# Attention and routed experts on one core: an own bank for projections in quads 8 to 15, the product with V in two parts, best experts by groups of batches

## The chip, the cores and the metric

One core of one Trainium2 chip runs the kernel. The metric is device microseconds of one execution; lower is better. Three runs of the kernel before gave 468.51, 470.33 and 470.53 us, a median of 470.33.

## What is computed

The input x is 8 batches of 512 tokens with 128 channels. The reference normalises x and adds two results to it:

```python
xn = layernorm(x)                               # over the 128 channels
q, k = rope(xn @ Wq), rope(xn @ Wk)             # 16 heads of 8 channels
attn = softmax(where(causal, q @ k.T / 8**0.5, -inf))
a = (attn @ (xn @ Wv)) @ Wo
logits = relu(xn @ rw1 + rb1) @ rw2 + rb2       # router, 8 experts
vals, ids = top_k(logits, 2); probs = softmax(vals)
# token t goes to its two experts, at most 512 rows each, in token order
f = sum_k probs_k * (relu(xn @ ew1[e] + eb1[e]) @ ew2[e] + eb2[e])
out = x + a + f
```

## The kernel before, in words

Work goes by *quads*: four heads of one batch, g = 4b + j, 32 of them. A quad has ten *units* u; n = 10g + u is the clock by which every engine's program is written out, and the order on each engine is fixed by these numbers. Engines meet through semaphores alone.

**TensorE** (`body`, L1391). Unit u first makes second scores (`scores_b`, L1269): keys by queries, in bf16 parts, with the turned row maxima as two further rows, 512 columns into a bank of a ring. The ring is banks 3 and 4, in quads 8 to 15 (`UNSHARED`, L82) banks 3, 4, 6 and 7, from quad 29 on 3, 4 and 6 (`ring`, L248). Then come, in this order: at u = 2 the turned maximum of the next quad (`turn_max`, L1263), row scores of the quad two ahead (`scores_a`, L1241, eleven of them over the units by `A_AT`, the last, a = 10, at u = 9, in banks 0 to 2), at u = 4 one projection (`project`, `project_v` or `project_o`), the side work `side(n)` (L1352), and at u = 8 (`WEIGH`) the product of the quad before with V (`weigh_v`, L1289, line L1300): for each of four key tiles kt four heads side by side, over 512, 384, 256 and 128 queries, 16 products in fp32. The profile's rows call it L1300; below it is *the blob*. Turned maxima, projections and the blob all go to bank 5, `bank_o`. So before the blob TensorE waits for what reads the projection: `rope_mul`, `v_copied` or `res_added` (L1422 to L1430), and before the next turned maximum for the eviction of the blob (`o_copied`, L1399).

**ScalarE** (`body`, L1111) takes the exponential of each unit (L1121) and its own part of the side work: it copies the turned maximum (`copy_max`), swaps halves of a projection (`swap`, L1023, two copies), and at u = 9, behind that unit's exponential, evicts the blob (`evict_o`, L1050).

**VectorE** (`body`, L772) takes the row maxima (`rowmax`, L619: L632 with a mask for one head, L634 for several), negates them at the end of a quad (`negate`, L636), multiplies the projection in the bank by the cosines (`ropes`, L578, line L583), splits into bf16 parts, and adds the output projection (`finish_add`, L657).

**POOL** masks the probabilities (L944) except in quads 8 to 14 and 29 to 31, where TensorE adds the mask (`MASKED_BY_PE`), widens V (`augment`), and scatters the tokens' rows to expert slots by 64 indirect DMAs (`scatter`, L905), spread over n from `SCATTER_FROM` to `SCATTER_TO` (74 to 151).

**SyncE** issues most DMAs in its own order, among them each quad's Q and K rows, the turned maxima (L312) and the experts' rows (`load_rows`, L353).

**Side work.** The router of batch r begins at n = `ROUTER_AT[r]` (2, 11, ... 47 for batches 2 to 7) and uses banks 6 and 7; its logits are kept at +9 (`KEEP`), so `ROUTED` is 57, and the normalisation of batch r + 1 stands on VectorE at +2 (`moments`) and +5. VectorE's `routing(n)` (L731) then finds the two best experts of all 4096 tokens: `best_of`, `rank_best`, `mark_best` for k = 0 in units 58, 59, 60 and for k = 1 in 61, 62, 63, each operation over 256 columns (32 token tiles by 8 experts) and each waiting for the one before (`step`, L500). Behind them: ScalarE's exponential of the gap (64), the counts on TensorE (65, L1377 and L1378), weights (65, 66), sums (67, 68), places (69), and ranks, firsts and slots for k = 0 (70, 71, 72) and k = 1 (73, 74, 75). Experts begin at n = 167, 182, ... 273 (`EXPERT_AT`) in banks 6 and 7.

## Time and profile before

| | |
|---|---|
| median of three runs | 470.33 us |
| the profiled execution | 470.58 us |
| its span | 468.8 us |
| busy: TensorE, VectorE, ScalarE, POOL | 431.4 (92%), 358.0 (76%), 285.2 (61%), 243.2 (52%) us |
| mean granted clock of TensorE | 0.967 of 2.4 GHz |
| the blob (L1300) | 77.4 us, 992 records |
| second scores (L1281), row scores (L1252, L1256) | 124.8; 91.0 and 37.8 us |
| exponentials (L1121), row maxima (L632, L634) | 183.4; 157.3 and 64.6 us |

Rows name engines as PE (TensorE; PEld its weight loads), DVE (VectorE), ACT (ScalarE), POOL and SP (SyncE). A busy share of PE includes the time in which a product leaves the array, so a full PE row doesn't mean that columns stream all the time. PEclk is the granted clock: 1.00 is 2.4 GHz, 0.50 is 1.2 GHz, and a value between is a mean over both. "[0.63 <-DVE rope L583]" behind a row is idle time of that engine just ahead of it and who ended it. fp32 products stand as two records each.

### The profile page before, as it was taken

The numbers are of one execution on the slowest core, as the hardware profiler recorded it, in microseconds if no ns is written. First come the engines' busy times: TensorE is split into PE (matmuls) and PEld (weight loads), VectorE is DVE, ScalarE is ACT, GpSimd is POOL, SyncE is SP. The second block draws the span as 40 slices with busy tenths as digits, with TensorE's granted clock in tenths as the row PEclk, the third lists the DMA queues.
The fourth block names the chain that finished last, engine by engine and source line by source line (L and its number), as shares of the span: only waits on it lengthen the run. The fifth ranks groups of instructions, "written<-read, shape, count | busy, mean of one in ns | idle before, by whom it ended". The sixth has DMA issues, their size and how long they took to land.

```text
span 468.8 us, 9364 instructions
## 1 busy us (share of the span) xinstructions
PE 431.4 (92%) x3137; PEld 237.5 (51%) x3137; DVE 358.0 (76%) x1024; ACT 285.2 (61%) x553; POOL 243.2 (52%) x388
## 2 busy tenths in 40 slices
PE   6989899999987799999998999999899999999987
PEld 2534445454443334555454456746374655566545
DVE  5888988668589868997998769676978767677735
ACT  1435777668673446766775678466746465566583
POOL 6113554334441458777878336583928384555700
PEclk9899999999996769999999899999989999999999
DMA  7352763612231323484455237554636572633367
GB/s 219 110 134 51 205 176 90 198 57 76 73 97 63 115 69 101 136 213 140 123 158 154 64 101 196 141 114 128 145 112 121 159 171 77 145 86 87 72 165 222
DMA packets 63593, 59.34 MB, mean 127 GB/s; under 512 B 10370, under 2 KB 52022, under 8 KB 63546
## 3 DMA queue, kind: packets, MB, share of 16 engines
q1 hardware_dynamic: 55696, 54.99, 41.1%
q0 software_dynamic: 6656, 3.38, 5.7%
q10 hardware_dynamic: 1194, 0.38, 0.4%
q8 instruction: 25, 0.41, 0.4%
q14 instruction: 22, 0.18, 0.1%
HBM read 34.57 MB, written 26.90 MB: 131 GB/s over the span
## 4 chain that ended last, share of the span: by engine, by line
PE 63%; DVE 17%; ACT 9%; issue 8%; POOL 1%; DMA 1%; ACTq 0%; POOLq 0%; DVEq 0%
PE bank L1300 15%; PE bank L1281 10%; PE bank L1347 6%; PE bank L1252 6%; PE bank L1212 5%; DVE bank L632 4%; PE bank L1256 3%; PE bank L1339 3%; PE bank L1234 3%; ACT probs L1121 2%; PE bank L1261 2%; DVE rmax L634 2%; ACT rope L1030 1%; ACT rope L1031 1%; PE bank L1219 1%
## 5 line engine op out<-in xcount | busy, mean ns | idle before, releaser
L1121 ACT ACTIVATE probs<-bank 128x512 f32<-128x512 f32 x320 | 183.4, 603 | 118.9 <-PE bank L1281 91.3
L632 DVE CUSTOM_DVE_ANT_0 bank<-bank,wide_mask 128x512 f32<-128x512 f32 (+1 forms) x256 | 157.3, 639 | 68.9 <-PE bank L1252 67.9
L944 POOL TENSOR_SCALAR_AFFINE_SELECT probs<-probs 128x256 f32<-128x256 f32 (+1 forms) x220 | 89.3, 508 | 139.6 <-ACT probs L1121 138.6
L1281 PE MATMUL bank<-Q,K 74*128 74x512 bf16 (+3 forms) x512 | 124.8, 306 | 5.6 <-ACT probs L1121 4.3
L1252 PE MATMUL bank<-K,Q 72*128 72x512 bf16 (+1 forms) x256 | 91.0, 361 | 6.4 <-DVE rmax L632 3.1
L1300 PE MATMUL bank<-probs,vaug 128*32 128x512 f32 (+1 forms) x992 | 77.4, 455 | 3.4 <-DVE rope L583 2.5
L1281 PEld LDWEIGHTS bank<-Q,K 74*128 74x128 bf16 x512 | 47.2, 100 | 62.4 <-issue 26.7
L914 POOL DMA_INDIRECT slot_rows<-xrow,slot x64 | 65.4, 1021 | 19.0 <-issue 17.8
L634 DVE TENSOR_REDUCE rmax<-bank 128x2 f32<-128x512 f32 (+1 forms) x96 | 64.6, 688 | 9.3 <-PE bank L1261 8.9
L931 POOL DMA_INDIRECT ffn_rows<-eo,back x32 | 50.8, 1589 | 10.7 <-issue 10.7
L1300 PEld LDWEIGHTS bank<-probs,vaug 128*32 128x32 f32 x992 | 30.0, 113 | 50.6 <-issue 39.1
L1252 PEld LDWEIGHTS bank<-K,Q 72*128 72x128 bf16 x256 | 25.1, 99 | 33.6 <-issue 9.4
L1256 PE MATMUL bank<-K,Q 72*128 72x256 bf16 (+1 forms) x256 | 37.8, 251 | 3.4 <-DVE rmax L634 2.0
L632 DVE DVE_READ_ACCUMULATOR2_ANT rmax<- 128x1 f32 x256 | 36.2, 141 | 0.0
L1347 PE MATMUL bank<-w2s,hid 128*128 128x128 f32 x256 | 35.0, 281 | 0.8 <-ACT hid L1075 0.8
L1347 PEld LDWEIGHTS bank<-w2s,hid 128*128 128x128 f32 x256 | 33.7, 196 | 2.9 <-ACT hid L1075 1.8
L1212 PE MATMUL bank<-xnT,w1s 128*128 128x512 f32 x64 | 32.8, 598 | 2.4 <-ACT xnT L1010 2.4
L1339 PE MATMUL bank<-lgT,w1s 128*128 128x512 f32 x64 | 32.8, 593 | 0.5 <-ACT lgT L1069 0.5
L1016 ACT ACTIVATE hid<-bank,biases 128x512 f32<-128x512 f32 x32 | 22.1, 689 | 14.2 <-PE bank L1212 13.9
L1261 PE MATMUL bank<-maskb,identb 128*128 128x256 bf16 (+1 forms) x96 | 30.4, 317 | 0.0
L1075 ACT ACTIVATE hid<-bank,biases 128x512 f32<-128x512 f32 x32 | 22.2, 695 | 10.4 <-PE bank L1339 10.3
L1256 PEld LDWEIGHTS bank<-K,Q 72*128 72x128 bf16 x256 | 18.6, 99 | 15.3 <-DVE rmax L634 2.8
(159 smaller groups left out, 506.6 us busy)
## 6 DMA issues: line engine op xcount, KB each, us to landing
Q<-q_dram SPq DMA_DIRECT2D x31, 288.0 KB
K<-k_dram SPq DMA_DIRECT2D x93, 96.0 KB
o_dram<-osb SPq DMA_DIRECT2D x28, 256.0 KB
q_dram<-parts SPq DMA_DIRECT2D x8, 384.0 KB
k_dram<-parts SPq DMA_DIRECT2D x24, 128.0 KB
ffn_rows<-w2s SPq DMA_DIRECT2D x9, 256.0 KB, 3.6
slot_rows<-w2s SPq DMA_DIRECT2D x8, 264.0 KB, 4.2
dsp<-slot_rows SPq DMA_DIRECT2D x8, 264.0 KB, 3.8
```

The source lines that it names most:

```text
L632: v.tensor_tensor_reduce(cells, cells, wide_mask[:, S - keys:S], 1.0, -BIG, ALU.add, ALU.max, found).then_inc(s["rowmax_done"], 1)
L634: v.tensor_reduce(found, cells.rearrange("p (h n) -> p h n", n=keys), AXX, ALU.max).then_inc(s["rowmax_done"], 1)
L914: p.indirect_dma_start(slot_rows, bass.IndirectOffsetOnAxis(ap=slot[:, k, t:t + 1], axis=0), xrow[:, t, :], None, bounds_check=E * CAP - 1 ...
L931: p.indirect_dma_start(ffn_rows, bass.IndirectOffsetOnAxis(ap=back[:, i, t:t + 1], axis=0), eo[:, t * C:(t + 1) * C], None, bounds_check=N ...
L944: p.affine_select(out=tile, in_=tile, compare_op=ALU.is_ge, fill=0.0, base=0, pattern=[[0, tiles], [1, P]], channel_multiplier=-1).then_in ...
L1121: a.activation(probs[:, j % 2, u * 512:(u + 1) * 512], b_banks[n][:], ACT.Exp, scale=SCALE).then_inc(s["exp_done"], 1)
L1212: t.matmul(bank[:], w1r[:, h * P:(h + 1) * P], xnT[:, r * S:(r + 1) * S], start=True, stop=True).then_inc(s["hid_ready"], 1)
L1252: t.matmul(bank[:, 0:keys], Q[0:MROW, j, heads[0], qt * P:(qt + 1) * P], K[0:MROW, j, heads[0], 0:keys], start=True, stop=True).then_inc(s ...
L1256: t.matmul(bank[:, i * keys:(i + 1) * keys], Q[0:MROW, j, h, qt * P:(qt + 1) * P], K[0:MROW, j, h, 0:keys], start=(i == 0), stop=False, sk ...
L1281: ins = t.matmul(b_banks[n][:, c:c + w], K[0:BROWS, j, h, kt * P:(kt + 1) * P], Q[0:BROWS, j, h, kt * P:S], start=(i == 0 or not masked), ...
L1300: ins = t.matmul(bank_o[VW * h:VW * h + VW, kt * P:S], vaug[:, j, kt, h, :], probs[:, j % 2, at:at + w], start=(kt == 0), stop=(kt == TS - ...
L1347: ins = t.matmul(bank_proj[:, k * P:(k + 1) * P], hid[:, h, k * P:(k + 1) * P], w2s[:, i, h, :], start=(h == 0), stop=(h == HJ - 1))
```

## The change

- **Bank.** In quads 8 to 15 bank 7 (`bank_misc`) leaves the ring of second scores, which keeps banks 3, 4 and 6, and takes the turned maxima, the projections and the output projection (`bank_side`). Bank 5 then holds only the blob. The waits ahead of the blob on what reads the projection are left out there; new ones stand ahead of the turned maximum (`side_free`), and one ahead of the first expert's turn.
- **Blob.** In quads 4 to 30 `weigh_v` does key tiles 0 and 1 at u = 8 and tiles 2 and 3 at u = 9, behind that unit's scores, row scores and side work (`weigh_at`). Quads 1 to 3 keep u = 8, quad 31 keeps u = 6. The eviction stays at u = 9.
- **Routing.** The best experts are found for batches 0 to 3, 4 and 5, and 6 and 7 apart (`GROUPS`), in units 22 to 24, 40 to 42 and 58 to 60, over 128, 64 and 64 columns. Everything behind it stands three units earlier, and the scatter runs over n from 71 to 149.

```diff
-    TURN_MAX, PROJECT, WEIGH, EVICT_O = 2, 4, 8, 9
+
+    GROUPS = [(0, 4), (4, 6), (6, 8)]
+    GROUP_AT = [ROUTER_AT[last - 1] + KEEP + 1 for _, last in GROUPS]
+    TURN_MAX, PROJECT, EVICT_O = 2, 4, 9
 
     SCATTERS = [(k, t) for k in range(2) for t in range(NT)]
-    SCATTER_FROM, SCATTER_TO = ROUTED + 17, EXPERT_AT[0] - 16
+    SCATTER_FROM, SCATTER_TO = ROUTED + 14, EXPERT_AT[0] - 18
...
+
+    def weigh_at(g, kt):
+
+
+        if g == QUADS * B - 1:
+            return 6
+        return (8, 8, 9, 9)[kt] if g in range(QUADS, QUADS * B - 1) else 8
...
         def ring(g):
             if g in UNSHARED:
-                return (3, 4, 6, 7)
+                return (3, 4, 6)
             return (3, 4, 6) if g > LAST_EXPERT else (3, 4)
+
+
+        def bank_side(g):
+            return bank_misc if g in UNSHARED else bank_o
...
+            def group_of(i):
+
+
+                first, last = GROUPS[i]
+                return slice(first * TS, last * TS), slice(first * TS * E, last * TS * E), (last - first) * TS
+
+            def best_of(k, i):
+
+                tiles, cols, many = group_of(i)
                 if k == 0:
-                    dve.wait_ge(s["route_loaded"], 16 * 4)
-                    dve.wait_ge(s["lg_kept"], B)
+                    if i == 0:
+                        dve.wait_ge(s["route_loaded"], 16 * 4)
+                    dve.wait_ge(s["lg_kept"], GROUPS[i][1])
                 cur = (logits, others)[k]
-                step(v.tensor_reduce(top[k][:], grid(cur[:]), AXX, ALU.max))
-                step(v.tensor_tensor(grid(equal[:]), grid(cur[:]), wide(top[k][:], NT), ALU.is_equal))
...
+                step(v.tensor_reduce(top[k][:, tiles], grid(cur[:, cols]), AXX, ALU.max))
+                step(v.tensor_tensor(grid(equal[:, cols]), grid(cur[:, cols]), wide(top[k][:, tiles], many), ALU.is_equal))
...
+                step(v.tensor_tensor(grid(ranked[:, cols]), grid(equal[:, cols]), per_expert(erow[:, 0:E], many), ALU.mult))
+                step(v.tensor_reduce(top[2][:, tiles], grid(ranked[:, cols]), AXX, ALU.max))
+
+            def mark_best(k, i):
+
+                tiles, cols, many = group_of(i)
+                step(v.tensor_tensor(grid(hot[k][:, cols]), grid(ranked[:, cols]), wide(top[2][:, tiles], many), ALU.is_equal))
                 if k == 0:
-                    step(v.scalar_tensor_tensor(out=others[:], in0=hot[0][:], scalar=-BIG, in1=logits[:], op0=ALU.mult, op1=ALU.add))
+                    step(v.scalar_tensor_tensor(out=others[:, cols], in0=hot[0][:, cols], scalar=-BIG, in1=logits[:, cols], op0=ALU.mult, op1=ALU.add))
                 else:
-                    v.tensor_tensor(gap[:], top[1][:], top[0][:], ALU.subtract).then_inc(s["gap_ready"], 1)
-                    v.tensor_tensor(picked[:], hot[0][:], hot[1][:], ALU.add).then_inc(s["picked_ready"], 1)
+                    v.tensor_tensor(gap[:, tiles], top[1][:, tiles], top[0][:, tiles], ALU.subtract).then_inc(s["gap_ready"], 1)
+                    v.tensor_tensor(picked[:, cols], hot[0][:, cols], hot[1][:, cols], ALU.add).then_inc(s["picked_ready"], 1)
...
+                v.tensor_tensor(r, (bank_misc if b == B - 2 else bank_side(QUADS * (b + 1) + 3))[:], r, ALU.add).then_inc(s["res_added"], 1)
...
+                for i, start in enumerate(GROUP_AT):
+                    if n == start:
+                        best_of(0, i)
+                        rank_best(0, i)
+                    if n == start + 1:
+                        mark_best(0, i)
+                        best_of(1, i)
+                    if n == start + 2:
+                        rank_best(1, i)
+                        mark_best(1, i)
                 for k in range(2):
-                    if n == ROUTED + 1 + 3 * k:
-                        best_of(k)
-                    if n == ROUTED + 2 + 3 * k:
-                        rank_best(k)
-                    if n == ROUTED + 3 + 3 * k:
-                        mark_best(k)
-                    if n == ROUTED + 8 + k:
+                    if n == ROUTED + 5 + k:
                         route_weights(k)
-                    if n == ROUTED + 10 + k:
+                    if n == ROUTED + 7 + k:
                         sum_places(k)
-                    if n == ROUTED + 13 + 3 * k:
+                    if n == ROUTED + 10 + 3 * k:
                         route_ranks(k)
-                    if n == ROUTED + 14 + 3 * k:
+                    if n == ROUTED + 11 + 3 * k:
                         route_firsts(k)
-                    if n == ROUTED + 15 + 3 * k:
+                    if n == ROUTED + 12 + 3 * k:
                         route_slots(k)
-                if n == ROUTED + 12:
+                if n == ROUTED + 9:
                     route_places()
...
+                                ropes(prep, j, bank_side(QUADS * b + j))
...
-                if n == ROUTED + 7:
-                    act.wait_ge(s["gap_ready"], 1)
+                if n == ROUTED + 4:
+                    act.wait_ge(s["gap_ready"], len(GROUPS))
                     a.activation(small[0][:], gap[:], ACT.Exp).then_inc(s["gap_exp"], 1)
                     act.wait_ge(s["route_loaded"], 16 * 4)
                     a.copy(xrow[:, :, TOKEN], small[7][:]).then_inc(s["rows_ready"], 16)
-                if n == ROUTED + 9:
+                if n == ROUTED + 6:
...
+                t.matmul(bank_side(g - 1)[0:32, 0:P], negs[:, j % 2].rearrange("p k m -> p (k m)"), identb[:], start=True, stop=True).then_inc(s["mt_ready"], 1)
...
+                bank = bank_misc if b == B - 2 else bank_side(QUADS * (b + 1) + 3)
...
-                if n == ROUTED + 8:
+                if n == ROUTED + 5:
                     pe.wait_ge(s["route_loaded"], 16 * 4)
-                    pe.wait_ge(s["picked_ready"], 1)
+                    pe.wait_ge(s["picked_ready"], len(GROUPS))
...
                         if e == 0:
                             pe.wait_ge(s["exp_done"], NU * (UNSHARED[-1] + 1))
+                            pe.wait_ge(s["res_added"], (UNSHARED[-1] + 1) // QUADS - 1)
                         expert_turn(e)
...
+            def side_free(b, j):
+
+
+                if QUADS * b + j == UNSHARED[0]:
+                    pe.wait_ge(s["counts_copied"], 1)
+                    pe.wait_ge(s["hid_relu"], HJ * B)
+                elif j == 0:
+                    pe.wait_ge(s["res_added"], b - 1)
+                elif j < 3:
+                    pe.wait_ge(s["rope_mul"], 2 * prepared(b) + j)
+                else:
+                    pe.wait_ge(s["v_copied"], b + 2)
...
                         if u == TURN_MAX + (g == 0):
-                            at_least(pe, s["o_copied"], g - 1)
+                            if g in UNSHARED:
+                                side_free(b, j)
+                            else:
+                                at_least(pe, s["o_copied"], g - 1)
...
-                                project(prep, j, bank_o)
+                                project(prep, j, bank_side(g))
                             if j == 2 and not last:
-                                project_v(b + 1, bank_o)
+                                project_v(b + 1, bank_side(g))
                             if j == 3 and b > 0 and not last:
                                 project_o(b - 1)
...
-                        if u == (6 if last and j == 3 else WEIGH) and g > 0:
+                        if u == weigh_at(g, 0) and g > 0 and g not in UNSHARED:
                             if prep is not None and j < 2:
                                 pe.wait_ge(s["rope_mul"], 2 * prep + j + 1)
                             if j == 2 and not last:
                                 pe.wait_ge(s["v_copied"], b + 2)
                             if j == 3 and b > 0 and not last:
                                 pe.wait_ge(s["res_added"], b)
-                            for kt in range(TS):
+                        for kt in range(TS):
+                            if g > 0 and u == weigh_at(g, kt):
                                 weigh_v(*earlier((b, j)), kt)
```

## Rows read from the trace of the kernel before

**Rows 1.** Stretches: quads 4, 6, 7, 9 and 12; columns by header line.
```profile
core 0: us, PE busy (x) PEld busy (x) DVE busy (x) ACT busy (x) POOL busy (x), PEclk, DMA share, GB/s
106.50:122.50 16.00, 15.92 (x102) 7.63 (x102) 11.23 (x38) 11.47 (x22) 6.56 (x14) 1.00 0.21 65
136.30:155.60 19.30, 15.06 (x83) 6.77 (x81) 16.47 (x50) 8.25 (x20) 4.18 (x11) 0.73 0.26 80
155.60:172.30 16.70, 13.68 (x80) 5.59 (x78) 12.40 (x37) 6.29 (x13) 8.43 (x15) 0.69 0.30 93
182.70:193.40 10.70, 9.79 (x82) 5.12 (x81) 9.93 (x27) 8.20 (x18) 8.78 (x11) 1.00 0.38 110
213.40:223.60 10.20, 9.48 (x82) 5.12 (x81) 8.26 (x24) 7.22 (x15) 7.78 (x8) 1.00 0.46 136
```

**Rows 2.** Stretches: two within quads 6 and 7, quads 8-15, quads 16-28.
```profile
136.30:147.10 10.80, 6.59 (x35) 3.71 (x34) 10.42 (x29) 4.68 (x12) 2.80 (x7) 0.87 0.47 143
155.60:161.30 5.70, 3.98 (x28) 2.27 (x25) 5.42 (x17) 3.58 (x8) 2.84 (x7) 1.00 0.58 175
172.30:254.30 82.00, 76.96 (x656) 42.13 (x654) 71.42 (x196) 57.74 (x116) 64.74 (x72) 1.00 0.51 146
254.30:436.70 182.40, 172.92 (x1295) 105.92 (x1295) 136.73 (x365) 112.53 (x216) 102.53 (x181) 0.98 0.49 122
```

**Rows 3.** Waits within 172 to 254 us: us in total, times, longest.
```profile
PEld bank L1267 <- ACT osb L1057: 3.2, 7, 0.7
PE bank L1300 <- DVE rope L583: 2.5, 4, 0.6
...
PE bank L1300 <- DVE res L660: 0.3, 1, 0.3
```

**Rows 4.** Timeline, weight loads of the blob of quad 10: start, us, idle before.
```profile
200.00 0.16 PEld L1300 LDWEIGHTS bank<-probs,vaug 128*32 128x32 f32 x8 [0.18 <-issue]
...
201.53 0.56 PEld L1300 LDWEIGHTS bank<-probs,vaug 128*32 128x32 f32 x12 [0.19 <-issue]
202.29 0.11 PEld L1281 LDWEIGHTS bank<-Q,K 74*128 74x128 bf16 x2 [0.20 <-issue]
```

**Rows 5.** Timeline, TensorE, quad 22: the turned maximum.
```profile
341.05 0.22 PE L1267 MATMUL bank<-identb,negs 128*32 128x128 bf16 x1 [1.66 <-DVE negs L644]
```

**Rows 6.** Timeline, VectorE, quad 6: three operations of the routing.
```profile
140.52 0.41 DVE L519 TENSOR_REDUCE top<-picked 128x32 f32<-128x256 f32 x1
140.96 0.43 DVE L520 TENSOR_TENSOR totals<-picked,top 128x256 f32<-128x256 f32 x1
...
144.59 0.19 DVE L534 TENSOR_TENSOR gap<-top 128x32 f32<-128x32 f32 x1
```

**Rows 7.** Timeline, VectorE, quads 2 and 4: row maxima after idle time.
```profile
83.36 0.57 DVE L632 CUSTOM_DVE_ANT_0 bank<-bank,wide_mask 128x384 f32<-128x384 f32 x1 [1.24 <-PE bank L1252]
89.72 0.70 DVE L632 CUSTOM_DVE_ANT_0 bank<-bank,wide_mask 128x512 f32<-128x512 f32 x1 [2.21 <-PE bank L1252]
...
109.44 0.69 DVE L634 TENSOR_REDUCE rmax<-bank 128x2 f32<-128x512 f32 x1 [0.45 <-PE bank L1261]
110.96 0.69 DVE L634 TENSOR_REDUCE rmax<-bank 128x4 f32<-128x512 f32 x1 [0.83 <-PE bank L1261]
```

**Rows 8.** Timeline, TensorE, quads 6 and 7: two of its idle times.
```profile
145.27 1.19 PE L1377 MATMUL bank<-picked,eo 128*128 128x256 f32 x2 [1.08 <-DVE picked L535]
...
161.65 0.61 PE L1256 MATMUL bank<-K,Q 72*128 72x256 bf16 x2 [0.84 <-DVE rmax L634]
```

**Rows 9.** The scatter's line on POOL, and SyncE's first load of expert rows.
```profile
L914 POOL DMA_INDIRECT slot_rows<-xrow,slot x64: 969/974/1392, 161.9 to 252.9; - x64
its engine sat idle before it (us, times) until:
  issue: 17.8, 63
...
258.93 0.42 SPq L360 DMA_DIRECT2D dsp<-slot_rows  x1
```

More of the change, by code:

```diff
@@ L791, in body @@
                             if j < 2 and a == PROJECT + 2 + late:
-                                ropes(prep, j, bank_o)
+                                ropes(prep, j, bank_side(QUADS * b + j))
                             if j < 2 and a == PROJECT + 3 + late and b not in POOL_TURNS:
@@ L1063, in copy_max @@
                 at_least(act, m_loaded[(j + 2) % 4], 16 * b + (16 if j > 1 else 0))
-                a.copy(negm[:, j % 2, :], bank_o[0:32, 0:P]).then_inc(s["negm_ready"], 1)
+                a.copy(negm[:, j % 2, :], bank_side(g - 1)[0:32, 0:P]).then_inc(s["negm_ready"], 1)
             def turn_rows(e):
@@ L1128, in body @@
                             if u == PROJECT + 1 + (n < NU):
-                                swap(prep, j, bank_o)
+                                swap(prep, j, bank_side(g))
                         if prep is not None and j in (1, 2):
@@ L1135, in body @@
                         if j == 2 and u == PROJECT + 1 and not last:
-                            copy_v(b + 1, bank_o)
+                            copy_v(b + 1, bank_side(g))
                         if g == 0 and u < 2:
@@ L1317, in project_o @@
                     pe.wait_ge(s["eh_relu"], HJ * E)
-                bank = bank_misc if b == B - 2 else bank_o
+                bank = bank_misc if b == B - 2 else bank_side(QUADS * (b + 1) + 3)
                 for i in range(TS):
```

10 lines of the change are left out of this document (2 added, 8 removed).

## The prediction

> **What bounds the kernel now.** I read the page's shares first (the table above), then stretches of ten units each, one for each group of four heads (a "quad"; unit u = 0 to 9, n = 10 x quad + u), then idle times in order of time. TensorE busy 92% and VectorE 76% hide three regimes. In quad 4 [rows 1] and in quads 16 to 28 together [rows 2] TensorE is nearly full (15.92 of 16.00 us, 172.92 of 182.40) and VectorE has some 3 to 5 us to spare in a quad. In quads 6 and 7 VectorE sets the pace: it is busy 10.42 of 10.80 us and 5.42 of 5.70 in the two stretches cut out there, with TensorE at 6.59 and 3.98 [rows 2]. Half clock follows each of them: a mean granted clock of 0.73 over 19.3 us and of 0.69 over 16.7 us [rows 1] is 2 x 0.27 x 19.3 = 10.4 and 2 x 0.31 x 16.7 = 10.4 us at 1.2 GHz. Quads 8 to 15 take 82.0 us, 10.25 each; TensorE is busy 76.96 of them and VectorE 71.42 [rows 2], more in a quad with ropes' totals (9.93 of 10.70 in quad 9), less in quad 12 (8.26 of 10.20) [rows 1].
>
> The profiled execution took 470.58 us around its span of 468.8; the median of the runs is 470.33. I sum against 470.58 and let the 0.25 us between them be.
>
> **Part 1: own bank in quads 8 to 15.** Today the product with V (the blob) waits until the projection has left bank_o. TensorE stands 2.5 us in four places for the rope product and 0.3 us for the added rows [rows 3]. All of it is on TensorE's path and all of it goes: bank 7 now holds what they wait for. The turned maxima wait on the eviction (3.2 us of weight-load idle, seven times [rows 3]), but the negated maxima that they need as well come just ahead of it, so that this wait passes to them; by itself it is worth nothing. The price is a ring of three banks for second scores, not four. ScalarE is busy 7.22 of 10.20 us in quad 12 [rows 1]; a unit takes some 1.0 us, the exponential 0.6, and a swap of 1.2 us delays one by about a unit, which three banks still cover: 0, and at most 1 us in each of the four quads that swap. `side_free` adds waits ahead of the turned maximum, with the rest of unit 2 behind them; each asks for something that ended half a quad before, so 0. TensorE's idle caps the gain: 82.0 - 76.96 = 5.0 us.
>
> **Part 2: the blob cut in two** (quads 4 to 30, 27 of them: key tiles 0 and 1 at u = 8, tiles 2 and 3 at u = 9). The blob begins at 200.00, its tile 2 at 201.53, and the next product at 202.29 [rows 4]. Tiles 0 and 1 are 896 columns in 1.53 us, so the 384 of tiles 2 and 3 should take 0.66; they take 0.76: 0.10 us is lost on the way out. The way in shows a weight-load idle of 0.18 with nothing to wait for, of which I count 0.12. One more pair of edges then costs 0.22 us in a quad, 27 x 0.22 = +5.9 where TensorE is the limit. The Trainium skill's TensorEngine Tiling (Array Packing) speaks against this part: changing the tiling mode drains TensorE. The rows of the blob agree with it; by that rule alone the part can only cost.
>
> What comes back: the row maximum a = 10 runs between the halves, so VectorE gets it 0.76 us earlier, and with it the negated maxima. TensorE waits for these at the turned maximum up to 1.66 us [rows 5], 2.9 us in three places in quads 16 to 30, and the eviction ends 0.6 us sooner against the blob, as one exponential less stands before it, which frees the ring of two. I take -3.2 for the 19 shared quads (4 to 7, 16 to 30) against 19 x 0.22 = +4.2: +1.0. In quads 8 to 15 the cut costs 8 x 0.22 = +1.8 and gives about 0.3 before each of eight turned maxima, -2.4: -0.6. With the 2.8 of part 1, quads 8 to 15 give -3.4. Ends: +1.8 (drains, nothing returned) and -5.0.
>
> **Part 3: best experts by groups.** An operation on 256 columns takes 0.42 us and on 32 columns 0.19; the next dependent one starts 0.03 to 0.04 us after its end [rows 6]. On a line through both, 128 columns take 0.29 and 64 take 0.22 (estimates). Today 12 wide operations and a narrow one make 12 x 0.46 + 0.19 = 5.7 us in units 58 to 63. The first group makes 12 x 0.33 + 0.17 = 4.1, the second and third 12 x 0.26 + 0.17 = 3.3 each: 10.7 in all, 5.0 us more VectorE work. The Trainium skill's VectorE: DVE Perf Modes (its section on the TRN2 errata) tells of a fixed cost for each instruction and advises large tiles; the two durations agree with a fixed cost. Taken by itself it makes this part a loss of up to those 5.0 us.
>
> What decides is where the operations fall. Group 1 runs in quad 2, units 22 to 24, where VectorE has had no pause and does the moments too. Of its 4.1 us the idle of 1.24 at 83.36 takes part [rows 7]; of the 2.9 left, TensorE's three banks of row scores hide about one unit, 1.1, and the idle of 2.21 behind the blob swallows VectorE's lag but not TensorE's: +1.8. Group 2 runs in quad 4, units 40 to 42, with idles of 0.45 and 0.83 inside [rows 7]; of 3.3 - 1.3 = 2.0 us the later idle of that quad (16.00 - 11.23 = 4.8 in all [rows 1]) takes most: +0.4. Together +2.2. Ends: 0 (all hidden) and +4.9 (7.4 us less the three idles).
>
> In quads 5 to 7 VectorE gets 5.7 - 3.3 = 2.4 us less to do, and it is the pace there: -2.4. The counts (TensorE stood 1.08 us before them [rows 8]), ranks and slots come three units earlier but as dense as now: the two quads hold 28.87 us of VectorE work [rows 1] where two of quads 8 to 15 hold 17.86, so routing has 11.0 us in units 60 to 75, 0.69 a unit; after, 9.1 in units 60 to 72, 0.70. So TensorE is starved as now, for a shorter time. I expect the first half-clock stretch to stay and the second, which stands behind the ranks (idle of 0.84 us at 161.65 [rows 8]), to shrink or go: 6 us less at half clock, 3.0 us of stream. Quads 5 to 7 give -5.4. Ends: 0 and -9.0, as 28.87 - 1.9 = 27.0 us of VectorE work is the floor of two quads that take 36.0.
>
> POOL scatters 64 times 0.97 us plus 0.31 between them [rows 9], without a pause in quads 8 to 14. It starts three units earlier, with two more scatters in quad 7, worth 2.6 us. If quads 8 to 15 shrink by 3.4 it ends 0.8 us later against quad 16, and its last scatter ended 5.1 us before SyncE issued the load of the expert rows at 258.93 [rows 9]: 0. The new wait before the first expert's turn asks for rows added a quad earlier: 0.
>
> **Sum:** -3.4 (quads 8 to 15) + 1.0 (cut elsewhere) + 2.2 (early groups) - 5.4 (quads 5 to 7) = -5.6: 470.6 - 5.6 = **465.0 us**.
>
> **Rivals.**
> - *Full clock in quads 6 and 7.* The unbroken run of full VectorE has 2.4 us less to do and TensorE's wait for the counts may vanish; against it stands the same density. Then the two quads go to their floor: 470.6 - 3.4 + 1.0 + 2.2 - 9.0 = 461.4. Chance 0.17.
> - *VectorE stays the pace and stalls only move.* Row maxima take the place of the rope waits in quads with totals (9.93 of 10.70 us speaks for it) and both half-clock stretches stay. Only the two waits in quads like 12 are won, -1.2: 470.6 - 1.2 - 2.4 + 2.2 + 1.0 = 470.2. This is also the case of a change that doesn't do what it says: the wait goes and nothing starts earlier. Chance 0.22.
> - *The drains decide (slower).* Place: the new edges of the blob in 27 quads, at 0.22 us, nothing returned, and the clock as now: 470.6 - 2.8 - 2.4 + 2.2 + 5.9 = 473.5. Net of what the cut returns, it decides from 0.16 us lost in a quad. For it: TensorE is near full in quads 16 to 28. Against: VectorE stands 2.21 us behind the blob [rows 7], so somebody waits for its end today. Chance 0.13.
> - *Expert rows late.* POOL ends over 5 us later against quad 16, and the first expert waits. It needs quads 8 to 15 shorter by nearly 8, beyond their cap unless POOL slows: about 468. Chance 0.04.
>
> The forecast has 0.44.
>
> **The numbers.** 0.5% is 2.35 us, about what a measurement of this kernel can tell from no change: faster is below 468.0, slower above 472.7. Faster: the forecast and the full clock, with a part of the second and of the last rival, 0.67. Slower: the drains and a little of the early groups' upper end, 0.15. Same: 0.18. For eight in ten I reach down past the full clock to the cap of quads 8 to 15, and leave a little below, 458.5; and up through the second rival to the lower half of the drains, 472.0.
>
> **What would show it.** Right: no idle before the blob on the rope product in quads 8, 9, 12 and 13; quads 8 to 15 in 78.6 us; quads 6 and 7 near 31 us rather than 36.0 with less half clock; quads 2 and 4 together 2 us longer; the blob in parts of about 1.6 and 0.8 us. Wrong: quads 16 to 28 longer by over 2 us (drains), half clock in quad 2 or 4, second scores that wait for exponentials in quads 8 to 15, or two full stretches of half clock in quads 6 and 7.

## The result and the profile after

The changed kernel takes **464.06 us** (median of 4 runs, 462.57 to 464.87) against 470.43 us of the kernel before in the same comparison: a ratio of 0.987 (95% interval 0.983 to 0.991). The forecast was 465.0 us in a range of 458.5 to 472.0. The profiled execution took 464.22 us around a span of 462.5; that of before, 468.8. So the two traces differ by 6.3 us, and that is what the stretches add up to.

The same stretches as in [rows 1, 2], cut at the first exponential of a quad: quad 2, quads 6 and 7, quads 8 to 15, quads 16 to 28 (columns as in [rows 1]):

```profile
76.00:93.70 17.70, 16.91 (x112) 9.08 (x113) 14.94 (x54) 10.98 (x23) 5.40 (x13) 0.90 0.54 148
139.00:154.20 15.20, 12.12 (x82) 6.74 (x80) 14.24 (x47) 8.57 (x20) 3.96 (x10) 0.89 0.33 102
154.20:169.80 15.60, 12.57 (x79) 6.05 (x77) 12.94 (x40) 6.36 (x13) 10.25 (x17) 0.78 0.36 100
169.80:248.80 79.00, 77.95 (x655) 40.49 (x654) 71.68 (x194) 58.54 (x115) 62.56 (x66) 1.00 0.54 151
248.80:430.80 182.00, 173.39 (x1295) 101.76 (x1293) 137.69 (x364) 114.22 (x216) 103.50 (x185) 0.99 0.50 123
```

Quads 6 and 7 fall from 36.0 to 30.8 us. The granted clock in them is 0.89 and 0.78 where it was 0.73 and 0.69, so 2 x 0.11 x 15.2 + 2 x 0.22 x 15.6 = 10.2 us pass at 1.2 GHz instead of 20.8, worked in the same way. Quads 8 to 15 fall from 82.0 to 79.0 with the clock full in both. Quad 2 rises from 16.0 to 17.7. Quads 16 to 28 look unchanged (182.4 and 182.0), and that is a sum of two things of opposite sign, as the experiments show. Quads 4 and 5 together take 0.2 more, quads 29 to 31 give 0.5, and what stands ahead of quad 0 takes 0.8 more (it varies between 43.4 and 45.2 us from one trace to the next).

The waits in quads 8 to 15 (us in total, times, longest), to set against [rows 3]:

```profile
ACT osb L1085 <- PE bank L1328: 3.9, 9, 0.4
PEld bank L1309 <- ACT probs L1149: 3.0, 6, 0.6
...
DVE rope L607 <- ACT rope L1059: 1.8, 4, 0.5
...
PEld bank L1262 <- ACT negm L1092: 1.1, 4, 0.4
DVE oT L679 <- DMA rbc<-r_dram: 0.8, 2, 0.4
```

The blob (L1328 now) no longer waits for the rope product or for the added rows: no such line is left. TensorE's own idle there was 82.0 - 76.96 = 5.0 us and is 79.00 - 77.95 = 1.05. The blob's weight loads in quad 11, to set against [rows 4]:

```profile
205.78 0.16 PEld L1328 LDWEIGHTS bank<-probs,vaug 128*32 128x32 f32 x8 [0.27 <-issue]
...
207.43 0.11 PEld L1309 LDWEIGHTS bank<-Q,K 74*128 74x128 bf16 x2 [0.62 <-issue]
...
208.08 0.59 PEld L1328 LDWEIGHTS bank<-probs,vaug 128*32 128x32 f32 x16 [0.32 <-issue]
208.87 0.10 PEld L1309 LDWEIGHTS bank<-Q,K 74*128 74x128 bf16 x1 [0.20 <-issue]
```

It is cut: 1.65 us, a unit of other work, then 0.79 (expected: about 1.6 and 0.8). The new group operations on 128 columns in quad 2, VectorE's timeline, to set against [rows 6, 7]:

```profile
80.80 0.29 DVE L541 TENSOR_REDUCE top<-within 128x16 f32<-128x128 f32 x1
81.12 0.29 DVE L542 TENSOR_TENSOR totals<-within,top 128x128 f32<-128x128 f32 x1
81.45 0.29 DVE L548 TENSOR_TENSOR before<-totals,erow 128x128 f32<-128x128 f32 x1
```

0.29 us each at a pitch of 0.33: the estimate on the line through 32 and 256 columns holds. This also agrees with the Trainium skill's VectorE: DVE Perf Modes (the section on the TRN2 errata), by which each instruction pays a fixed cost: half the columns cost 0.29 and not 0.21 us.

One line is new, and the prediction had put it at nothing. The first expert's turn (L1355) in quad 16, with what SyncE waits for:

```profile
256.08 0.63 PE L1355 MATMUL bank<-ident,dsp 128*128 128x128 f32 x4 [1.91 <-DMA dsp<-slot_rows]
```

```profile
SPq L374 <- DMA slot_rows<-xrow,slot: 1.0, 1, 1.0
```

```profile
248.24 0.97 POOL L942 DMA_INDIRECT slot_rows<-xrow,slot  x1 [0.30 <-issue]
```

```profile
253.17 0.39 SPq L374 DMA_DIRECT2D dsp<-slot_rows  x1
```

The last scatter's issue ends at 249.21, and SyncE is released 4.0 us later (3.3 to 4.5 in the seven traces in which this load waits for the scatter). TensorE then stands 1.9 us for the expert rows. Against [rows 9] this says that the slack of before was not the 5.1 us between the last scatter's end and the load: it was 5.1 less some 4.0 of landing, about 1.1. The Trainium skill's DMA: Bandwidth & Descriptors (Anatomy of one DMA — SWDGE (gpsimd) path) has a fixed part of about 2.0 us for setup and completion; the 4.0 us here is twice that, and the measurement decides.

### The profile page after: what moved, and what is told of

Read it like the earlier page. It is cut to its first block, busy times and chain, and to the rows that moved or that the text cites. A ratio compares the mean times of both kernels' runs of the same rounds, so it can differ in the third digit from the quotient of the medians.

```text
span 462.5 us, 9383 instructions
## 1 busy us (share of the span) xinstructions
PE 431.4 (93%) x3137; PEld 232.0 (50%) x3137; DVE 362.6 (78%) x1050; ACT 288.6 (62%) x553; POOL 242.3 (52%) x388
## 4 chain that ended last, share of the span: by engine, by line
PE 54%; DVE 13%; POOL 13%; issue 11%; ACT 5%; DMA 3%; SPq 0%; POOLq 0%; DVEq 0%; ACTq 0%
POOL slot_rows L942 11%; PE bank L1328 11%; PE bank L1309 8%; PE bank L1375 6%; PE bank L1280 5%; PE bank L1240 5%; PE bank L1367 5%; PE bank L1284 3%; DVE bank L656 2%; ACT probs L1149 2%; PE bank L1247 2%; PE bank L1289 2%; DMA res<-in_L_attn_x_dram 1%; PE bank L1262 1%; DMA slot_rows<-xrow,slot 1%
## 5 line engine op out<-in xcount | busy, mean ns | idle before, releaser
L1149 ACT ACTIVATE probs<-bank 128x512 f32<-128x512 f32 x320 | 182.9, 600 | 93.8 <-PE bank L1309 74.6
L972 POOL TENSOR_SCALAR_AFFINE_SELECT probs<-probs 128x256 f32<-128x256 f32 (+1 forms) x220 | 87.4, 505 | 131.8 <-ACT probs L1149 131.0
L1309 PE MATMUL bank<-Q,K 74*128 74x512 bf16 (+3 forms) x512 | 123.5, 303 | 3.4 <-ACT probs L1149 2.7
L1328 PE MATMUL bank<-probs,vaug 128*32 128x512 f32 (+1 forms) x992 | 81.6, 451 | 0.7 <-DVE res L684 0.7
L942 POOL DMA_INDIRECT slot_rows<-xrow,slot x64 | 66.7, 1042 | 18.8 <-issue 18.8
L1328 PEld LDWEIGHTS bank<-probs,vaug 128*32 128x32 f32 x992 | 26.7, 110 | 45.8 <-issue 37.2
L1280 PEld LDWEIGHTS bank<-K,Q 72*128 72x128 bf16 x256 | 24.9, 98 | 27.8 <-issue 7.3
L1240 PE MATMUL bank<-xnT,w1s 128*128 128x512 f32 x64 | 33.9, 616 | 2.4 <-ACT xnT L1038 2.4
L1375 PE MATMUL bank<-w2s,hid 128*128 128x128 f32 x256 | 34.0, 275 | 0.8 <-ACT hid L1103 0.8
L1375 PEld LDWEIGHTS bank<-w2s,hid 128*128 128x128 f32 x256 | 32.7, 192 | 2.9 <-ACT hid L1103 1.8
L1085 ACT COPY osb<-bank 128x512 f32<-128x512 f32 x31 | 18.2, 586 | 12.9 <-PE bank L1328 12.1
```

Of the source, the lines that this page charges most:

```text
L942: p.indirect_dma_start(slot_rows, bass.IndirectOffsetOnAxis(ap=slot[:, k, t:t + 1], axis=0), xrow[:, t, :], None, bounds_check=E * CAP - 1 ...
L972: p.affine_select(out=tile, in_=tile, compare_op=ALU.is_ge, fill=0.0, base=0, pattern=[[0, tiles], [1, P]], channel_multiplier=-1).then_in ...
L1149: a.activation(probs[:, j % 2, u * 512:(u + 1) * 512], b_banks[n][:], ACT.Exp, scale=SCALE).then_inc(s["exp_done"], 1)
L1240: t.matmul(bank[:], w1r[:, h * P:(h + 1) * P], xnT[:, r * S:(r + 1) * S], start=True, stop=True).then_inc(s["hid_ready"], 1)
L1280: t.matmul(bank[:, 0:keys], Q[0:MROW, j, heads[0], qt * P:(qt + 1) * P], K[0:MROW, j, heads[0], 0:keys], start=True, stop=True).then_inc(s ...
L1309: ins = t.matmul(b_banks[n][:, c:c + w], K[0:BROWS, j, h, kt * P:(kt + 1) * P], Q[0:BROWS, j, h, kt * P:S], start=(i == 0 or not masked), ...
```

## The experiments

The theory: each part is worth what its stages show (own bank -2.8; cut -0.6 in quads 8 to 15 and +1.0 elsewhere; groups +2.2 early, -5.4 in quads 5 to 7). Rivals: the groups carry all and the rest is noise; the cut only costs; half clock moves about and makes the parts inseparable. For each kernel I read the length of the stretches, between first exponentials, beside its time. The stretches come from one trace of each kernel and the medians from all its runs; the two need not agree (bank_only's trace is its fastest run, 466.4 us, against a median of 469.3). In brackets, the time in a stretch at 1.2 GHz by the record of the clock (worked from the rounded means it comes out up to 0.3 us higher). Each ratio is against runs of before on the same chip, whose medians were 469.8 to 470.4.

| kernel | quad 2 | quads 5-7 | quads 8-15 | quads 16-28 | median us (runs) | ratio [95%] |
|---|---|---|---|---|---|---|
| before | 16.0 | 49.8 (20.5) | 82.0 | 182.4 (6.8) | 470.4 | |
| after | 17.7 (3.4) | 45.2 (10.2) | 79.0 | 182.0 (3.4) | 464.1 (4) | 0.987 [0.983, 0.991] |
| bank_only | 16.0 | 49.4 (17.1) | 81.6 (3.4) | 179.7 (3.4) | 469.3 (12) | 1.000 [0.997, 1.003] |
| cut_only | 16.0 | 48.4 (13.7) | 81.1 | 183.5 (3.4) | 469.6 (12) | 0.998 [0.995, 1.001] |
| groups_only | 17.7 (3.4) | 44.4 (13.7) | 83.0 | 185.2 (10.2) | 470.1 (12) | 0.998 [0.995, 1.001] |
| no_cut | 17.8 | 45.5 (13.7) | 79.5 | 181.0 (3.4) | 466.2 (12) | 0.993 [0.990, 0.996] |
| ring3 | 17.7 (3.4) | 48.2 (13.7) | 82.0 | 180.8 (3.4) | 469.6 (12) | 0.999 [0.996, 1.002] |
| half_first | 17.8 | 44.9 (10.2) | 79.2 | 184.3 (6.8) | 467.1 (6) | 0.990 [0.985, 0.995] |
| late_group | 16.0 | 45.6 (10.2) | 78.8 | 182.1 (3.4) | 464.4 (6) | 0.985 [0.981, 0.990] |
| one_group | 16.0 | 48.6 (17.1) | 78.8 | 181.4 (3.4) | 465.8 (6) | 0.987 [0.982, 0.993] |
| late_no_cut | 17.7 (3.4) | 44.5 (13.7) | 79.8 | 180.5 (3.4) | 465.5 (10) | 0.990 [0.987, 0.994] |
| own_cuts | 16.0 | 45.1 (10.2) | 79.0 | 179.9 (3.4) | 460.0 (6) | 0.983 [0.978, 0.988] |
| picked_cuts | 16.0 | 44.5 (10.2) | 79.5 | 181.1 (3.4) | 461.4 (6) | 0.981 [0.977, 0.985] |
| after_again | 17.8 | 44.7 (10.2) | 78.9 | 182.9 (6.8) | 464.2 (6) | 0.990 [0.985, 0.994] |

What a stretch of half clock costs can be read off pairs: quad 3 takes 15.24 us in most traces and 16.82 where 3.4 us of half clock fall in it (cut_only, late_group). A stretch of 3.4 us costs about 1.7 us (half of it), and its place differs between two runs of one program: in the first trace of after one is in quad 2, in the second (after_again) none. So I compare stretches of full clock with each other, or take off half the bracket. That price holds where TensorE is the limit. In quads 5 to 7 it is lower: *ring3* and before have the same program there and take 48.2 us with 13.7 at half clock and 49.8 with 20.5, so 6.8 us of half clock cost 1.6 and not 3.4. One program's traces also differ there by up to 0.9 us at equal half clock (45.2 in after, 44.7 in after_again, 45.6 in late_group).

**One part at a time.** From the changed kernel, two parts each are taken back:

```diff
 bank_only: all 256 columns in one group, steps of routing back at their units, and
-        return (8, 8, 9, 9)[kt] if g in range(QUADS, QUADS * B - 1) else 8
+        return 8
 cut_only: one group as above, own bank and its waits taken out:
-            return bank_misc if g in UNSHARED else bank_o
+            return bank_o
-                return (3, 4, 6)
+                return (3, 4, 6, 7)
 groups_only: both lines of bank_only's and cut_only's, groups as in after
```

> Part 1 alone: the own bank, a ring of three and side_free; the blob whole at u = 8, routing as before. Theory (the waits before the blob go, VectorE has just room for it): quads 8 to 15 take 79.2 us rather than 82.0, all else as before, 467.6 us in all, and no idle before the blob on the rope product. Rival (VectorE stays the pace, stalls only move to the row maxima): 8 to 15 take 80.8 or more, 469.2 us. Rival (a ring of three holds TensorE up at the swaps): over 82 us, with idle of TensorE before L1309 on exponentials in quads 8, 9, 12 and 13.

> Part 2 alone: the blob in two parts in quads 4 to 30; banks, waits and routing as before. Theory (0.22 us of drain for each cut, about as much returned): quads 8 to 15 take 81.4 us, quads 16 to 28 within 1 us of 182.4, 470.8 us in all. Rival (drains decide): quads 16 to 28 at 185 us, 475 us in all. Rival (the cut is what wins in quads 8 to 15, as the last row maximum runs between the halves): quads 8 to 15 at 80 us or less, 468 us.

> Part 3 alone: best experts by groups and all behind it three units earlier; banks and blob as before. Theory (VectorE is the pace in quads 6 and 7, and row scores stall in quad 2): 467.2 us; quads 6 and 7 together 30.6 to 32 us rather than 36.0; quad 2 takes 17.8 us rather than 16.0 with TensorE waiting for row maxima there, whether or not its clock falls. Rival for quad 2 (only the half clock of 3.4 us costs something there and VectorE's 4 us are hidden): quad 2 takes 16.0 us if its clock doesn't fall, 17.7 if it does.

None of the three differs from before by more than its measurement can tell, though the three together give 6.4 us. The stages say in part why. *bank_only*: its 469.3 us in all and its 81.6 in quads 8 to 15 are the rival's figures, but 3.4 us of the stretch are at half clock in quad 15, so that it is 79.9 at full clock, -2.0. The idle before the blob on the rope product is gone, and quads 8, 9, 12 and 13 are 2.6 us shorter than before, which is what the theory said. *cut_only* has -0.8 in quads 8 to 15 (forecast -0.6) and pays elsewhere: quads 16 to 28 are 1.1 us longer with 3.4 us less at half clock. *groups_only* has -5.4 in quads 5 to 7 and +1.7 in quad 2, near the forecast (half clock and idle lie together in this quad 2, so this run doesn't tell them apart), and then gives it back: +1.0 in quads 8 to 15 and +2.7 in quads 16 to 28. VectorE's norm waits 3.1 us there for the spread reciprocals (DMA rbc), 1.6 in before; but it waits 3.2 in bank_only too, so that the cause of the +1.0 isn't shown. Of the +2.7, 2.5 stand in quad 16:

```profile
260.81 1.09 PE L1355 MATMUL bank<-ident,dsp 128*128 128x128 f32 x4 [2.74 <-DMA dsp<-slot_rows]
```

Here the turn stands 2.7 us for the expert rows and 6.8 us of half clock lie in this quad (16.9 us; 12.6 in picked_cuts, which waits 1.0 us and has none). The scatter isn't late here, as its last issue ends at 248.89. The load comes 7.3 us later, behind another transfer in SyncE's order, and lands 4.5 us after its issue, where the changed kernel's takes 2.8:

```profile
255.38 0.72 SPq L326 DMA_DIRECT2D Q<-negm  x1
256.15 0.42 SPq L374 DMA_DIRECT2D dsp<-slot_rows  x1
```

In cut_only the wait is 3.7 us and in bank_only 0.7, and there SyncE does wait for the last scatter: these parts shorten the quads beside the scatter and don't start it earlier, which is what the groups do. This is one way in which the parts help each other that their prices don't contain. It is worth 2 us at most (below), so that the larger part of what is missing between the single parts and the whole stays unexplained.

**Two parts, and the ring alone.** *no_cut* is the changed kernel with the blob whole; *ring3* the kernel before with one bank taken from its ring in quads 8 to 15 and put to no use.

```diff
 ring3, in before
-                return (3, 4, 6, 7)
+                return (3, 4, 6)
```

> The changed kernel with the blob whole at u = 8 everywhere (parts 1 and 3). Theory (the cut is worth about nothing in sum): 463.7 us, quads 8 to 15 at 79.2 to 79.6, quads 16 to 28 at 182.4. Rival (the cut brings the gain once the bank is free, as without it VectorE and ScalarE stand 2 us behind the whole blob): 466.5 us or more. Rival (drains): 460 us or less, with quads 17, 20, 23 and 26 at 13.7 us as before rather than the 14.5 of the changed kernel.

> The kernel before with a ring of three banks (3, 4 and 6) for second scores in quads 8 to 15, bank 7 unused there and nothing else changed: the price of the bank by itself. Theory (ScalarE keeps up with three): quads 8 to 15 within 0.4 us of 82.0, 470.4 us in all. Rival (the fourth bank carried ScalarE over the blob and the swaps): quads 8, 9, 12 and 13 longer by 0.5 us or more each, 472.5 us.

The bank and the groups together give 4.3 us, and the whole 2.1 more; the intervals of the two kernels touch. So the medians stand nearer to the rival (466.5 or more: the cut brings the gain). The stretches don't say so: outside quads 6 and 7, whose half clock differs, the cut takes 0.2 us more than it gives. *ring3* settles one term: quads 8 to 15 take 82.0 us with three banks as with four. The price of the fourth bank is 0, as forecast. By chance this trace has a half-clock stretch in quad 2 and there shows that half clock alone costs the same 1.7 us as the groups alone:

```profile
76.10:93.80 17.70, 16.91 (x113) 9.24 (x113) 11.94 (x41) 11.00 (x22) 5.51 (x13) 0.90 0.50 147
```

```profile
74.80:92.50 17.70, 15.53 (x112) 8.41 (x113) 15.26 (x54) 11.07 (x22) 6.16 (x13) 1.00 0.53 147
```

The first row is ring3 (no group, VectorE 11.94, clock 0.90), the second after_again (group 1, VectorE 15.26, clock 1.00). The changed kernel's own first trace has both and takes 17.70 as well: the two do not add up, since TensorE at half clock fills the time in which it would have waited.

**Where group 1 belongs.**

```diff
 late_group
-    GROUP_AT = [ROUTER_AT[last - 1] + KEEP + 1 for _, last in GROUPS]
+    GROUP_AT = [27, 40, 58]
 one_group
-    GROUPS = [(0, 4), (4, 6), (6, 8)]
+    GROUPS = [(0, 8)]
```

> The changed kernel with the first group in units 27 to 29 rather than 22 to 24, so behind the normalisation and into VectorE's idle of 2.2 us behind the blob of quad 2. Theory (what costs 1.7 us in quad 2 is row scores that stall behind moments and group together): quad 2 takes 16.0 to 16.5 us rather than 17.7, quad 3 unchanged, 462.8 us in all. Rival (4.1 us of VectorE work cost 1.7 us wherever they stand): quads 2 and 3 together stay at 32.9 us.

> The changed kernel with one group of all batches in units 58 to 60: the wide operations as before (5.7 us of VectorE work) but pressed into three units, and all behind them three units early as in the change. Nothing is left out. Theory (VectorE's amount of work is what counts in quads 5 to 7, its place in quad 2): quad 2 back to 16.0 us, quads 5 to 7 longer by 2.4 us than the 45.2 of the change, 464.8 us in all. Rival (the early start is the whole gain, the groups only move work): quads 5 to 7 at 45.2 us, 462.4 us in all. Rival (a denser VectorE starves TensorE for longer and the clock falls for longer): quads 5 to 7 at 49 us or more.

In units 27 to 29 the same operations cost nothing: quad 2 is back at 16.0 us with VectorE at 14.24 of them. Quads 2 and 3 together still take 32.8, the rival's figure, but that is the half clock in quad 3; *own_cuts* (below) has the first group in the same units and no half clock there, and takes 16.0 and 15.3. The early groups' +1.7 is thus a matter of units. The whole time doesn't follow: 464.4 us is no gain over the changed kernel. With one group the quads 5 to 7 are 3.4 us longer than after's (6.9 us more at half clock), between the 2.4 of the theory and the third rival's 49 us, and the rival by which the early start is the whole gain fell. That is what the groups buy there; it is paid partly by quad 2, so that the whole is only some 1.7 us behind, within what 6 runs can tell.

**What the cut costs behind quad 16.** Two traces with group 1 in units 27 to 29, blob whole and blob cut everywhere; quads 8 to 15 and 16 to 28 of each, whole first:

```profile
169.30:249.10 79.80, 76.23 (x651) 41.56 (x650) 70.89 (x196) 58.02 (x115) 63.03 (x69) 1.00 0.53 150
249.10:429.60 180.50, 171.95 (x1298) 104.47 (x1297) 136.35 (x364) 112.33 (x215) 102.15 (x182) 0.99 0.51 124
```

```profile
170.10:248.90 78.80, 77.82 (x655) 40.53 (x653) 71.69 (x194) 58.31 (x115) 62.34 (x66) 1.00 0.53 151
248.90:431.00 182.10, 173.38 (x1295) 101.82 (x1293) 137.14 (x364) 114.11 (x216) 103.41 (x185) 0.99 0.50 123
```

```diff
 late_no_cut: late_group, and
-        return (8, 8, 9, 9)[kt] if g in range(QUADS, QUADS * B - 1) else 8
+        return 8
```

> The kernel after with the first group in units 27 to 29 and the blob whole everywhere. Theory (the cut is worth something only beside early groups and the own bank: 0.5 us in quads 8 to 15, 0.3 in quad 4, 0.5 at the end, and costs 1.1 in quads 17 to 28): near 464.5 us, within 1 us of the same kernel with the cut (464.4), since what it gives and what it costs are about equal; quad 2 at 16.0 us, quads 8 to 15 at 79.5, quads 16 to 28 at 181. Rival (the cut carries 2 us of the gain, as 466.2 against 464.1 says): 466.

In quads 8 to 15 the cut makes TensorE busy 1.6 us more (0.20 a quad; 0.22 was forecast) and still shortens the stretch by 1.0. The Trainium skill's TensorEngine Tiling (Array Packing), under Key Properties, says that a change of tiling mode drains TensorE: the busy time agrees, and here the drain is more than paid. In quads 16 to 28 TensorE is busy 1.4 us more (2.1 in quads 17 to 28, 0.17 a quad), and the stretch is 1.6 us longer: nothing is returned. 0.5 of the 1.6 stand in quad 16, where late_group's expert turn waits 2.4 us for its rows and late_no_cut's doesn't, so that the cut's own cost is 1.1; after against no_cut gives 1.1 too. By the medians late_no_cut (465.5) lies between the theory's 464.5 and the rival's 466, and the pair doesn't settle what the cut is worth in all. The loss isn't spread evenly. With the cut, quads 17, 20, 23 and 26 are 0.5 to 0.9 us longer each (3.0 in sum), while 18, 21, 24 and 27 are 0.3 to 0.6 shorter (1.7 in sum). Quad 17 of the changed kernel in order of time:

```profile
272.20 0.60 ACT L1149 ACTIVATE probs<-bank 128x512 f32<-128x512 f32 x1
...
273.16 1.71 PE L1328 MATMUL bank<-probs,vaug 128*32 128x512 f32 x16
...
275.23 0.60 ACT L1149 ACTIVATE probs<-bank 128x512 f32<-128x512 f32 x1 [2.43 <-PE bank L1309]
275.25 1.05 PE L1375 MATMUL bank<-w2s,hid 128*128 128x128 f32 x8
...
276.23 0.86 PE L1328 MATMUL bank<-probs,vaug 128*32 128x256 f32 x16
...
277.16 0.59 ACT L1085 COPY osb<-bank 128x512 f32<-128x512 f32 x1 [1.33 <-PE bank L1328]
...
277.64 0.60 ACT L1149 ACTIVATE probs<-bank 128x512 f32<-128x512 f32 x1
```

and of own_cuts, where its blob is whole:

```profile
268.42 0.60 ACT L1149 ACTIVATE probs<-bank 128x512 f32<-128x512 f32 x1
...
269.37 2.36 PE L1328 MATMUL bank<-probs,vaug 128*32 128x512 f32 x32
...
272.10 0.60 ACT L1149 ACTIVATE probs<-bank 128x512 f32<-128x512 f32 x1 [3.08 <-PE bank L1309]
...
272.59 0.58 ACT L1085 COPY osb<-bank 128x512 f32<-128x512 f32 x1
...
273.42 0.60 ACT L1149 ACTIVATE probs<-bank 128x512 f32<-128x512 f32 x1 [0.26 <-PE bank L1309]
```

An expert's result (L1375, 1.05 us) stands between the halves. ScalarE's eviction waits 1.33 us for the second half, and the next exponential comes 277.64 - 275.23 = 2.4 us after the one before, against 273.42 - 272.10 = 1.3. Counted from the exponential before both (272.20 and 268.42), the cut has the earlier one 0.65 us sooner, and the next has lost 1.1 again. Three variants follow from this:

```diff
 half_first: in the changed kernel, second half ahead of the unit's side work
+                        for kt in range(TS):
+                            if g > 0 and u == weigh_at(g, kt) == 9:
+                                weigh_v(*earlier((b, j)), kt)
                         side(NU * g + u)
 own_cuts: late_group, and
+        return (8, 8, 9, 9)[kt] if g in (4, *range(6, 16), 29, 30) else 8
 picked_cuts: late_group, cut where a quad had been shorter with it
+        return (8, 8, 9, 9)[kt] if g in (4, 6, 7, 9, 13, 15, 16, 18, 19,
+                                         21, 22, 24, 25, 27, 30) else 8
```

> The changed kernel with the second half of the blob ahead of the side work of u = 9 instead of behind it. Theory (the eviction waits for the second half, and where an expert's result of 1 us stands between, the next quad's exponentials and scores wait for the eviction: quads 17, 20, 23 and 26 took 14.53, 14.53, 14.93 and 15.88 us with the cut and 13.70, 13.70, 14.08 and 15.04 without): those four come back to within 0.3 us of the times without the cut, quad 18, 21, 24 and 27 keep their 0.3 to 0.6 us of gain, 461 us in all. Rival (the drain of the array costs there, wherever the half stands): the four stay at 14.5, 14.5, 14.9 and 15.9, 464 us.

> First group in units 27 to 29; the blob cut in quads 4, 6 to 15, 29 and 30 only, whole in 5 and 16 to 28. Theory (in quads 17, 20, 23 and 26 an expert result stands ahead of the second half, the eviction waits for it, and a cut there costs 0.83 us each; elsewhere in 16 to 28 it gives 0.1 to 0.6): quads 16 to 28 at about 181, the whole 1 us shorter than with all cuts: 463.5 us. Rival (a cut only moves time from one quad to the next): no difference, 464.4.

> First group in units 27 to 29; the blob cut only in those quads that were shorter with the cut than without (4, 6, 7, 9, 13, 15, 16, 18, 19, 21, 22, 24, 25, 27, 30). Theory (each quad's difference is its own): the gains of 18, 19, 21, 24, 25 and 27 (2.3 us in sum) stay and the 3.4 us of 17, 20, 23 and 26 go: quads 16 to 28 at 178.5 to 179, the whole near 461.5 us. Rival (the gain in a quad is what its neighbour had lost before): those gains go with the losses, 463.5 to 464.4.

*half_first* missed both forecasts (467.1 us for 461 or 464). It repairs quads 17 and 20 by 0.5 us (from 14.53 to 14.03), quad 23 by 1.3 (14.93 to 13.60) and quad 26 by 0.1, and loses elsewhere (19 from 14.89 to 15.62, 24 from 12.27 to 13.20, 27 from 13.50 to 14.42, and 22 by 2.4, with 3.4 us of half clock). Why it loses isn't shown: late work of the expert is my guess, but quad 4, which has none, also rises from 15.71 to 16.44. *own_cuts* holds: quads 16 to 28 take 179.9 us against late_group's 182.1 at the same half clock, -2.2 (forecast: some -1.1). 0.6 of that stand in quad 16 (a shorter wait for expert rows) and some 0.6 more are scatter, as late_no_cut, whole there too, took 180.5. Its trace is shorter than late_group's by more than that (456.9 and 462.7), but 1.6 of it is the half clock in quad 3 and 1.4 the time ahead of quad 0, neither of which the edit touches. *picked_cuts* tests whether a quad's difference is its own, and it isn't: quads 17 and 20 take 14.10 us in it, where whole blobs around them give 13.70 and cut ones 14.53. Half of the loss of quad 17 comes from the cut of quad 16, and half_first's 14.03 is about what that leaves. Its quads 16 to 28 stand at 179.4 us at full clock, not at the 178.5 that single differences add up to.

**The control.**

> The kernel after once more, as a control on the same chip: 464.1 us, ratio 0.987; the half-clock stretches may lie elsewhere than in its first profile, each of 3.4 us worth 1.7. If it comes out at 465 or more, the steps of under 1 us between the versions above are not to be told apart.

464.2 us again, at a ratio of 0.990 rather than 0.987. On the same chip own_cuts took 460.0 (458.7 to 464.6) and picked_cuts 461.4 (458.5 to 462.2), against 462.4 to 467.3 of the changed kernel; the means are 461.0, 460.9 and 464.5. Both beat both kernels, the changed one by some 3.5 us; between the two no difference is shown. By the stretches of own_cuts, quad 2 gives 1.7 us of this and quads 16 to 28 about 2; late_group, which has the first of these two, shows no gain in its median. The control also prices the wait for the expert rows: its quad 16 has none, the same half clock, and takes 13.9 us, where the first trace took 14.3 with 1.9 us of waiting.

```profile
247.10:261.00 13.90, 11.97 (x78) 5.79 (x76) 10.81 (x26) 8.70 (x17) 6.64 (x19) 0.88 0.34 91
```

```profile
248.80:263.10 14.30, 12.11 (x79) 5.19 (x76) 9.23 (x24) 8.64 (x17) 7.68 (x22) 0.88 0.33 90
```

So a wait of 1.9 us goes with 0.4, which is no more than quad 16 varies between kernels without a wait (13.9 in after_again, 14.3 in no_cut, 14.4 in before, the same half clock in each); one of 3.7 us (cut_only, quad 16 at 16.0, again the same half clock) goes with 2.1 over after_again.

## Why the prediction held, and where it didn't

| term | forecast | measured |
|---|---|---|
| own bank, quads 8-15 | -2.8 | -2.0 (bank_only) and -2.4 (no_cut) against before, -3.5 (no_cut against groups_only) |
| ring of three | 0 | 0 (ring3) |
| cut, quads 8-15 | -0.6 | -0.5 to -1.0 |
| cut elsewhere | +1.0 | +1.1 (17-28), +0.1 (4, 5), -0.5 (29-31) |
| early groups | +2.2 | +1.7 (quad 2), +0.1 (quad 4) |
| quads 5-7 | -5.4 | -5.4 (groups_only), -4.6 (after) |
| expert rows | 0 | 0 to 0.4 in the changed kernel, about 2.1 in cut_only |
| sum | -5.6 | -6.3 in the traces |

The measured terms come from different pairs and don't add up to the -6.3. Two parts of it were in no forecast: quads 16 to 28 have one half-clock stretch less, -1.7, and the time ahead of quad 0 is +0.8. Without both it is -5.4.

- **Own bank.** Mechanism right: quads 8, 9, 12 and 13, where the blob had waited for ropes, are 3.1 us shorter in the changed kernel, and the other four give nothing in sum. Against before the forecast size was 0.4 to 0.8 too large; beside the groups the gain is larger than forecast. Quads 10 and 14, in which VectorE waits for the spread reciprocals, are even a little longer (10.41 and 10.54 before, 10.70 each after): there "VectorE stays the pace" is true.
- **The cut.** The cost of an edge was near in quads 8 to 15 (0.20 measured, 0.22 forecast; 0.17 in 17 to 28), and the sum of its return there too. The forecast spread this return over eight turned maxima, 0.3 each; measured, only quads 9, 11, 13 and 15 are shorter with the cut (by 0.21 to 0.45 us, late_group against late_no_cut), the others up to 0.15 longer. Wrong was where it costs behind quad 16: I took the edge as the price and an earlier eviction as the return. The eviction comes later in the quads with an expert's result between the halves. That step failed, though its sum was near (+0.7 for +1.0). What the cut is worth in the whole isn't settled: about 0 by the stretches, 1 to 2 us by the medians.
- **Early groups.** Quad 2 was right in size (+1.7 for +1.8), and late_group and own_cuts bear out that its units are the cause; quad 4 cost 0.1 and not 0.4.
- **Quads 5 to 7.** Right in kind, but the -5.4 was partly luck, since both terms in it were mis-sized. I counted 6 us less at half clock as 3.0 us, half of them. By ring3 and before, 6.8 us less give only 1.6 here. At equal half clock (13.7 us) groups_only takes 44.4 us and ring3 48.2: less and earlier VectorE work gives 3.8, where I had 2.4. Nor did the first half-clock stretch stay and the second go: in the changed kernel the first falls from 10.2 to 3.4 us and the second to 6.8, and 0.8 us less are gained than forecast, of which the cut in quad 5 takes 0.5 (14.4 for 13.8). The wait for the counts didn't vanish, it is 1.5 us; the turned maxima of quads 6 and 7 hold TensorE 2.4 more, which before didn't have:

```profile
PE bank L1295 <- DVE negs L668: 2.4, 2, 1.7
PE bank L1405 <- DVE picked L559: 1.5, 1, 1.5
```

- **Expert rows.** Here I reasoned wrongly: I compared the end of the last scatter's issue with the issue of the load, 5.1 us apart [rows 9], and called it slack. 4.0 of it were the landing. The rival with 0.04 is real in part; it cost 0.4 us or nothing in the changed kernel, whose second trace has no such wait, and more in cut_only.
- **Quads 16 to 28** "unchanged" hide +1.3 us at full clock (182.4 - 3.4 = 179.0; 182.0 - 1.7 = 180.3) under one half-clock stretch less. That stretch is luck of the run: after_again has two, and its quads 16 to 28 are then +0.5.
- **Signs of being wrong.** Two of those named did show. Half clock stood in quad 2 of the first trace; after_again has none there, and ring3, without any group, has it. Second scores wait for exponentials in quads 8 to 15: 3.0 us of weight-load idle in six places, where before had 0.5 in two. TensorE's own idle there is 1.05 us in all, so this costs 1 us at most.

What stays open: whether an earlier scatter, or an expert's result in a unit without a half of the blob, would win more on top of own_cuts was not tried. Why the parts give 6.4 us together and little singly is shown only for the expert rows. What makes a half-clock stretch fall in quad 0, 2, 3 or none is not settled either; the same program shows different ones.

## What to carry to other kernels

Three parts that each show no gain in the median can be worth 6 us together, and here the reason is only partly known; read each part in its own stretch before you drop it, and set stretches of half clock apart first. Half clock costs half its time only where TensorE is the limit. A product cut in two pays where nothing long stands between its halves, and costs where its reader, here the eviction, then waits for the longer thing between. The slack of a chain of DMAs ends at the landing of its last one, not at its issue.
